# A graph network on one core: GpSimd's ranking scatters by single units, each awaited

## The diff under test

GpSimd waits for one unit instead of two, sends its 8 scatters, and then waits until these 8 have landed before it looks at the next unit. Each DMA adds 16 to `s_sc[b]`, so turn `i` ends for buffer `b` at `(i + 1) * 16 * 8`. The other engines' programs are as they were.

```diff
                     with pool.Fori(0, NBT // 4) as i:
-                        for c in range(2):
-                            pool.wait_ge(s_pos[2 * c], i + 1)
-                            pool.wait_ge(s_pos[2 * c + 1], i + 1)
+                        for b in range(4):
+                            pool.wait_ge(s_pos[b], i + 1)
                             pool.sem_inc(s_tick, 1)
-                            for b in (2 * c, 2 * c + 1):
-                                for j in range(BT):
-                                    pool.indirect_dma_start(rec_d, bass.IndirectOffsetOnAxis(posS[b][:, j:j + 1], 0),
-                                                            payS[b][:, j:j + 1], None).then_inc(s_sc[b], 16)
+                            for j in range(BT):
+                                pool.indirect_dma_start(rec_d, bass.IndirectOffsetOnAxis(posS[b][:, j:j + 1], 0),
+                                                        payS[b][:, j:j + 1], None).then_inc(s_sc[b], 16)
+                            pool.wait_ge(s_sc[b], i * (16 * BT) + 16 * BT)
                     for b in range(4):
                         pool.wait_ge(s_sc[b], 16 * BT * (NBT // 4))
```

## The computation

```python
src = jax.random.randint(..., (200000,), 0, 6250, jnp.int32)
dst = jnp.minimum((6250 * jax.random.uniform(...) ** 2.0).astype(jnp.int32), 99999)
...
a = jax.ops.segment_sum(msgs, dst, num_segments=num_nodes)          # layer 0, four steps
h_prime = jax.ops.segment_sum(attention[:, None] * h[src], dst, num_segments=num_nodes)
dst_emb = jax.ops.segment_sum(messages, edge_dst, num_segments=num_dst)
seg_sum = jax.ops.segment_sum(edge_attr, row, num_segments=N)
seg_max = jax.ops.segment_max(edge_attr, row, num_segments=N)
```

## The kernel as it stood

| What | Before |
|---|---|
| Median of three runs | 14307.02 us |
| Profiled execution, own time | 14305.75 us |
| Its span in the profile | 14304.3 us |
| TensorE / VectorE / ScalarE / GpSimd busy | 69% / 56% / 33% / 53% |
| Granted TensorE clock, mean | 0.801 |
| Granted clock, 1800 to 2000 us | 0.50 |
| TensorE busy, 1800 to 2000 us | 168.76 us of 200 |
| VectorE busy, 1800 to 2000 us | 144.63 us of 200 |
| GpSimd busy, 1800 to 2000 us | 142.49 us of 200 |
| First and last scatter start | 756.31 and 2994.64 us |

### Profiler output for the unedited kernel

One profiled execution on the slowest core, in us unless ns is written; L12 is line 12 of the kernel. 1 busy time (PEld: TensorE's weight loads), 2 busy tenths in 40 slices (PEclk: granted clock), 3 DMA queues, 4 the chain that ended last, 5 costly groups with the idle time before them and its releaser, 6 DMA issues. The chain is left out here.

```text
span 14304.3 us, 236645 instructions
## 1 busy us (share of the span) xinstructions
PE 9916.2 (69%) x62314; PEld 5097.6 (36%) x62314; DVE 8051.1 (56%) x22342; ACT 4706.9 (33%) x8462; POOL 7587.6 (53%) x9052
## 2 busy tenths in 40 slices
PE   3488888867777777769998999799999411111163
PEld 2333333322222222226444666566666200000022
DVE  6977777767777777765777200100244466666641
ACT  2233333347777777752000100100100133333300
POOL 0067777766666666644888477467200144444402
PEclk9955555579998998889999999899999655555586
DMA  2000000024444444445999699599699411111192
GB/s 53 0 3 0 0 0 0 0 99 159 159 158 159 158 159 159 159 142 206 389 389 386 253 374 375 179 381 368 252 420 409 151 72 72 72 64 71 54 397 112
DMA packets 939833, 2508.57 MB, mean 175 GB/s; under 512 B 257484, under 2 KB 754485, under 8 KB 830805
## 3 DMA queue, kind: packets, MB, share of 16 engines
q1 hardware_dynamic: 667094, 2096.48, 38.7%
q0 software_dynamic: 272192, 404.52, 8.5%
HBM read 1712.95 MB, written 794.52 MB: 175 GB/s over the span
## 5 line engine op out<-in xcount | busy, mean ns | idle before, releaser
L1329 PE MATMUL ps_all<-C,H 128*64 128x512 f16 x28812 | 3352.5, 382 | 56.1 <-issue 50.8
L799 POOL DMA_DIRECT2D cnt_d<-R x3984 | 2243.3, 563 | 1070.0 <-ACT R L758 605.3
L758 ACT ACTIVATE R<-ps_all 128x512 f16<-128x512 f32 x3984 | 2365.5, 597 | 978.9 <-DMA cnt_d<-R 711.2
L1329 PEld LDWEIGHTS ps_all<-C,H 128*64 128x64 bf16 x28812 | 1923.7, 110 | 1366.5 <-issue 182.3
L684 POOL DMA_INDIRECT rec_d<-payS,posS x1568 | 1609.6, 1026 | 1221.7 <-issue 620.0
L982 POOL DMA_INDIRECT srt_d<-row,plS x1568 | 1932.1, 1232 | 496.7 <-issue 464.0
L780 PE MATMUL ps_all<-R,Dw 128*128 128x512 f16 x3984 | 1486.2, 424 | 802.6 <-ACT R L758 785.7
L1827 POOL TENSOR_TENSOR E<-T,E 128x512 f32<-128x512 f32 (+1 forms) x637 | 1070.2, 1680 | 1299.7 <-ACT E L1802 1299.7
L1683 PE MATMUL ps_all<-C,HD 128*64 128x512 f32 (+1 forms) x1274 | 382.4, 758 | 1939.2 <-DVE HD L1780 1939.2
L776 PE MATMUL ps_all<-Kw,Sw 128*128 128x512 f16 x3984 | 1180.3, 424 | 122.8 <-DVE Kw L742 59.0
L737 DVE TENSOR_TENSOR Sw<-ioH,slT 128x512 f16<-128x512 f16 x996 | 689.4, 692 | 947.0 <-PE ps_all L780 937.7
(11 more groups left out here) (412 smaller groups left out, 14797.8 us busy)
## 6 DMA issues: line engine op xcount, KB each, us to landing
C<-cnt_d SPq DMA_DIRECT2D x1408, 896.0 KB, 10.9
C<-csum_d SPq DMA_DIRECT2D x98, 3136.0 KB, 16.7
cnt_d<-R SPq DMA_DIRECT2D x3984, 64.0 KB, 1.8
cnt_d<-R POOLq DMA_DIRECT2D x3984, 64.0 KB, 1.8
csum_d<-cs SPq DMA_DIRECT2D x168, 896.0 KB
seg_d<-res POOLq DMA_DIRECT2D x32, 1568.0 KB, 13.0
slab<-srt_d POOLq DMA_DIRECT2D x32, 808.5 KB, 18.3
rec_d<-payS,posS POOLq DMA_INDIRECT x1568, 2.1
```

Source lines behind the costliest of these rows:

```text
L758: act.activation(R[q][u][:, :], ps[q][u % 2], ACT.Copy).then_inc(s_ev[q], 1)
L799: eng.dma_start(cnt_d[half][bass.ds(to[q][u], HP, step=QP), :], R[q][u][half:P:2, :]).then_inc(done[q * 4 + u], 16)
L1329: mm = pe.matmul(acc[u % 2][d * D:(d + 1) * D, :], Hc[:, s, m * D:(m + 1) * D], C[b][:, k, d, :], start=s == 0 and m == 0, stop=s == NB - ...
```

## Timing with the edit

Slower: a run takes 1.4% more time than it did.

The changed kernel takes 14512.1 us (median of 6 runs, 14510.8 to 14520.83) against 14306.26 us before (median of 6). The ratio is 1.0144, with a 95% interval from 1.0131 to 1.0157: 206 us slower. The profiled execution took 14505.72 us, its span is 14504.2 us, 199.9 us more than before.

What follows compares the result with a forecast made beforehand. GpSimd was taken to set the ranking stage's pace at 12.2 us per unit; 196 units from about 745 us end at 3136 us, 139 us later, plus perhaps 10 us for longer scatters: 14450 us, range 14370 to 14540 us.

Steps and rivals of the forecast that it cites:

- Which engine has how much slack: Ranking stage: VectorE, TensorE and ScalarE set 11.42 us per unit; GpSimd's eight scatters take 10.75 us, slack about 0.7 us.
- Landing counted from the scatter's start, 2.1 us: End of each unit on GpSimd: the last scatter's landing, 2.1 us from its start, is added to every unit.
- 0.6 us from the landing to the next unit's first scatter: Between units on GpSimd: 0.6 us after the landing, estimated from the 0.78 us wake-up.
- 8 scatters, 9.48 us from first to last start: Within a unit on GpSimd: 9.48 us from first to last scatter start, part of 12.2 us per unit.
- The further 10 us: Ranking stage: occasional longer scatters, hidden by slack before the change, add perhaps 10 us.
- The four buffers absorb some lag, then GpSimd sets the pace: Ranking stage: buffers absorb some three units of lag, then VectorE waits for scatters at GpSimd's 12.2 us per unit.
- One unit's earlier start: Start of the ranking stage: GpSimd begins scattering one unit earlier, at about 745 us.
- Nothing later gives it back: After the ranking stage: its 139 us later end stays, since the next stage waits for all landings.
- The strongest way to the other side: Ranking stage: units of 11.3 us hide under 11.42 us and the tail shortens, 14297 us; chance 0.10 within 0.2%.

## Looking back

### Why the prediction was right, and what it mis-sized

The main cause of the measured 206 us is that GpSimd, which had 0.7 us of slack per unit, has to sit through the landing of its own last scatter 196 times. A unit then takes GpSimd 12.53 us on average, where VectorE had set a pace of 11.42 us. With the single units kept and the wait for the landing taken out, the kernel took 14302.6 us against 14310.15 us for the kernel before on the same chip, so the wait makes the loss. With the wait kept but aimed at the unit before, whose scatters have long landed, it took 14306.54 us, so it is the exposed latency and not the wait as an instruction. With a second such wait inside each unit it took 14839.76 us, 328 us above the changed kernel.

- **Which engine has how much slack.** The prediction read that VectorE places a unit every 11.42 us and GpSimd needs about 10.75 us for 8 scatters. Right on average: with pairs kept and one landing wait per pair, that slack hid most of the waits, and the loss was 24 us, not half of 206 us. The prediction also said that GpSimd waits at nearly every pair, 2.11 us. In the kernel before this holds for 64 of the 97 pairs after the first; 16 start with the ordinary gap of 0.30 us and 17 after about 1 us; nearly all of these are the two pairs behind a pause of the kind shown in the last section. The mean slack is 0.67 us per unit all the same.
- **Landing counted from the scatter's start, 2.1 us.** Right. The changed kernel shows 2.2 us, and start to start 2.95 us over a boundary. The Trainium skill ("DMA: Bandwidth & Descriptors", section "Anatomy of one DMA — SWDGE (gpsimd) path") gives a DMA from GpSimd's queue a fixed cost of about 2.0 us, most of it the write receipt of the target memory, and lets only the time for moving the bytes grow with their number. The trace agrees with the size (medians of 2.1 and 2.2 us for 128 records of 4 bytes); it does not split the time, so no run here shows that most of it is the receipt.
- **The step that was mis-sized: 0.6 us from the landing to the next unit's first scatter.** Together with the landing the prediction had 2.7 us from the last start to the next first start; the mean over 195 boundaries is 3.04 us. About 0.75 us pass after an ordinary landing, and at every fourth unit, where the loop turns, another 0.27 us. The landing itself was 2.2 us rather than 2.1. The difference of 0.34 us times 195 is 66 us, and the forecast of 14450 us was 62 us too low; the other errors nearly cancel. The 0.6 us rested on the 0.78 us between a placement's end and the next scatter, and then took less than that for no measured reason.
- **8 scatters, 9.48 us from first to last start.** Right by luck of the sample. In the changed kernel the median unit takes 9.37 us, and the mean is 9.49 us, mostly because of 16 rare pauses of 1.53 us. The unit that the prediction took from the kernel before had no pause and happened to be as long as that mean. The further 10 us that the prediction added for occasional longer scatters were therefore not needed.
- **The four buffers absorb some lag, then GpSimd sets the pace.** Right. VectorE's last placement ends 47 us before the last scatter starts, where it was 23 us before, and over the whole stage VectorE waits 651.1 us for landed scatters, where before it had no such wait.
- **One unit's earlier start.** Right: the first scatter starts at 745.88 us, 10.4 us earlier. It is worth that much once.
- **Nothing later gives it back.** Right to 4 us: the last scatter moved by 203.9 us, the span by 199.9 us.
- **The strongest way to the other side** was a unit of 11.3 us, hidden under 11.42 us. It needed every step inside the unit at 1.27 us and only 0.3 us after the landing. Both were false: the mean step was 1.36 us, and 0.75 us followed each landing.

### What to carry to other kernels

Here a scatter costs GpSimd its issue, 1.27 us from start to start; with a wait for the landing right behind it, it costs the latency too, 2.95 us. Compare that with the slack of the issuing engine in that stage, per unit, before placing such a wait: what fits into the slack is free, and what exceeds it counts in full, as many times as there are units. If a wait is needed for order or for buffers, aim it at an older batch: with 8 newer scatters sent in between, the same number of waits less one cost nothing measurable (14306.54 us against 14310.15 us).

### What the runs showed of the hardware that was not expected

**A pause every 96 scatters.** In the kernel before and in the changed one, one scatter in 96 starts after a gap of 1.83 us instead of 0.30 us: the 114th, the 210th and so on, 15 times before and 16 times after. GpSimd's timeline of the changed kernel shows one:

```profile
1827.63 0.97 POOL L682 DMA_INDIRECT rec_d<-payS,posS  x1 [2.00 <-DMA rec_d<-payS,posS]
1830.43 1.11 POOL L682 DMA_INDIRECT rec_d<-payS,posS  x1 [1.83 <-issue]
```

From start to start it is 2.80 us instead of 1.27 us. The same step stands at the same 16 ordinals in all four experiments, whatever the waits; only the last of them, the 1554th, is 2.5 us in the two runs without an exposed landing. It is always the second scatter of a unit. The 18th scatter shows no pause in any run; the 1554th shows none in the kernel before, where GpSimd had not idled ahead of it. The pauses cost 16 x 1.53 = 24 us where GpSimd sets the pace. Before the change the slack hid them: the pair behind a pause started with the ordinary gap of 0.30 us. What they are was not tried. 96 scatters are also three turns of GpSimd's loop in every kernel here, so the ordinals alone do not tell whether scatters or turns are counted; with the first turn written out ahead of the loop the ordinals stayed where they were.

**Scatters run longer beside VectorE's work, and some of its instructions beside scatters.** A scatter took 0.97 us in the last unit of the stage, when VectorE was done, but often 1.31 us, and now and then nearly 2 us, beside VectorE's work. The timeline of both engines in the changed kernel:

```profile
1804.88 1.22 DVE L173 TENSOR_TENSOR M<-iota,lF 128x1024 bf16<-128x1024 f32 x1
1805.64 1.31 POOL L682 DMA_INDIRECT rec_d<-payS,posS  x1 [0.30 <-issue]
1806.02 0.33 DVE L653 TENSOR_TENSOR base<-base,hist 49x177 int32<-49x177 int32 x1
1806.38 0.25 DVE L613 TENSOR_SCALAR part<-base 49x177 int32<-49x177 int32 x1
1806.55 0.45 DVE L614 TENSOR_SCALAR part<-base 49x177 int32<-49x177 int32 x1
1807.03 0.25 DVE L615 CAST lo<-part 49x177 f16<-49x177 int32 x1
```

The scatter that begins in the middle of these takes 1.31 us. The second `TENSOR_SCALAR` (L614) takes 0.45 us here; in the few units in which no scatter runs beside it (2 before, 3 after the change), this line takes 0.24 us, and beside scatters either 0.24 or 0.45 us. In the kernel before the scatters of nearly 2 us come at fixed ordinals, 10 and 27 scatters behind each pause, which suggests that a pause shifts what meets what; this was not tested. The Trainium skill ("SBUF — State Buffer", section "Who interferes with whom") says that a VectorE `tensor_scalar` or cast in a 2-port mode and GpSimd exclude each other for a whole instruction. The lines fit that, but no run here isolates it, and VectorE's two-input operations (L173, 1.22 us) run beside the long scatters too.
